# Normalised tokens split before they are turned, and turned by one DMA a batch instead of TensorE

## The diff under test

From the third batch on xn is split before it is transposed. ScalarE and VectorE read xn in SBUF, gathering the even and the odd features, and write both pieces into x_pieces. One transposing DMA, which SyncE issues in slot `TOKENS[b] + 2`, turns the eight 128x128 blocks of 16-bit values into xT_both, which holds xT_hi and xT_lo. TensorE's four transposes of these batches are gone; the latent product and the first gate and up product of a batch wait for the DMA. The first two batches stay as they were. So that the new tile fits, pT shares its memory with the tiles of the packed weights and scales, pk and sc, which are read only early.

```diff
@@ -135,8 +135,10 @@
         zero = sb("zero", [P, 1])
         rstd = sb("rstd", [P, TT])
         xn = sb("xn", [P, TT, D])
-        xT_hi = sb("xT_hi", [P, 3, KT, S], F16)
-        xT_lo = sb("xT_lo", [P, 3, KT, S], F16)
+
+        x_pieces = sb("x_pieces", [P, 2, KT, TT, P], F16)
+        xT_both = sb("xT_both", [P, 3, 2, KT, S], F16)
+        xT_hi, xT_lo = xT_both[:, :, 0], xT_both[:, :, 1]
 
         A_WQ, A_WKV, A_WK, A_WV, A_WO, A_END = 0, 512, 768, 1024, 1280, 1792
         aw = sb("aw", [P, A_END])
@@ -157,7 +159,6 @@
         probs = sb("probs", [P, PROBS, 3 * P])
 
         p_pieces = sb("p_pieces", [P, PAIRS, 2, 2 * 3 * P], F16)
-        pT = sb("pT", [P, KEPT, 2 * 3, P], F16)
         rowsum = sb("rowsum", [P, 2, TT, H])
         rrow = sb("rrow", [P, TT, H])
 
@@ -172,8 +173,11 @@
         i_lo = sb("i_lo", [P, 4, S], F16)
         ffn = sb("ffn", [P, 3, TT * D])
         o_sb = sb("o_sb", [P, TT * D])
-        pk = sb("pk", [P, IN_FLIGHT, 3 * S], I32)
-        sc = sb("sc", [P, IN_FLIGHT, 3 * S])
+
+        shared = sb("shared", [P, 6 * 3 * S])
+        pk = shared[:, 0:9 * S].bitcast(I32).rearrange("p (c n) -> p c n", n=3 * S)
+        sc = shared[:, 9 * S:18 * S].rearrange("p (c n) -> p c n", n=3 * S)
+        pT = shared[:, 0:12 * S].bitcast(F16).rearrange("p (h c q) -> p h c q", h=KEPT, q=P)
 
         sc_rows, give = sc[0:SPREAD * P // 16, SPREAD - 1, :], spread[0:SPREAD * P // 16, 0:SPREAD * P]
         moved = sb("moved", [P, 2, 3 * S], I32)
@@ -207,6 +211,7 @@
         x_loaded, res_loaded = [sem("x_loaded0"), sem("x_loaded1")], sem("res_loaded")
         bn_done, aggr_done, stats_ready = sem("bn_done"), sem("aggr_done"), sem("stats_ready")
         rstd_done, xn_ready = sem("rstd_done"), sem("xn_ready")
+        xT_loaded = [sem("xT_loaded0"), sem("xT_loaded1")]
         x_transposed, x_hi_done, x_split = sem("x_transposed"), sem("x_hi_done"), sem("x_split")
         lat_done, lat_hi_done, lat_split = sem("lat_done"), sem("lat_hi_done"), sem("lat_split")
         q_done, q_hi_done, q_split = sem("q_done"), sem("q_hi_done"), sem("q_split")
@@ -291,6 +296,15 @@
                 sp.dma_start_transpose(pT[:, h % KEPT:h % KEPT + 2, :, :].rearrange("p h c q -> p (h c) q"),
                                        p_pieces[:, m % PAIRS].rearrange("p h n -> p (h n)")).then_inc(pT_loaded[m % PAIRS], 16)
 
+            def transpose_tokens(b):
+
+                sp.wait_ge(x_split, b + 1)
+                if b > 2:
+                    sp.wait_ge(gu_done, last_step(b - 3) + 1)
+                    sp.wait_ge(q_done, b - 2)
+                sp.dma_start_transpose(xT_both[:, b % 3].rearrange("p a t (c s) -> p (a t c) s", c=TT),
+                                       x_pieces[:, :, :, :, :].rearrange("p a t c d -> p (a t c d)")).then_inc(xT_loaded[b % 2], 16)
+
             def load_residual(b):
                 if b > 0:
                     sp.wait_ge(ffn_done, b)
@@ -307,6 +321,8 @@
                 if n in (4, 7, 11):
                     load_chunk({4: 5, 7: 6, 11: 7}[n])
                 for b in range(B):
+                    if b > 1 and n == TOKENS[b] + 2:
+                        transpose_tokens(b)
                     if b > 1 and n == TOKENS[b - 2] + 2:
                         load_tokens(b)
                     if n == {0: 24, 1: 35, 2: 40}.get(b, STEPS * b + 5):
@@ -358,7 +374,10 @@
 
                 pool.wait_ge(rstd_done, b + 1)
                 if b > 0:
-                    pool.wait_ge(x_transposed, b)
+                    if b < 3:
+                        pool.wait_ge(x_transposed, b)
+                    else:
+                        pool.wait_ge(x_split, b)
                 nc.gpsimd.tensor_scalar(xn[:, t, :], x_in[:, b % 2, t, :], nm[:, t:t + 1], rstd[:, t:t + 1],
                                         ALU.add, ALU.mult).then_inc(xn_ready, 1)
 
@@ -451,9 +470,12 @@
                 hi_piece(aw_hi[:, c0:c1], aw[:, c0:c1], UP, aw_hi_done)
 
             def tokens_hi(b):
-                if b > 2:
-                    act.wait_ge(gu_done, last_step(b - 3) + 1)
-                    act.wait_ge(q_done, b - 2)
+                if b > 1:
+                    if b > 2:
+                        act.wait_ge(xT_loaded[(b - 1) % 2], 16 * ((b - 1) // 2))
+                    act.wait_ge(xn_ready, TT * (b + 1))
+                    hi_piece(x_pieces[:, 0], xn[:, :, :].rearrange("p c (d t) -> p t c d", t=KT), 1.0, x_hi_done)
+                    return
                 act.wait_ge(x_transposed, b + 1)
                 hi_piece(xT_hi[:, b % 3], m[:, :].rearrange("p (t s) -> p t s", t=KT), 1.0, x_hi_done)
 
@@ -662,6 +684,10 @@
 
             def tokens_lo(b):
                 dve.wait_ge(x_hi_done, b + 1)
+                if b > 1:
+                    lo_piece(x_pieces[:, 1], xn[:, :, :].rearrange("p c (d t) -> p t c d", t=KT),
+                             x_pieces[:, 0], 1.0, x_split)
+                    return
                 lo_piece(xT_lo[:, b % 3], m[:, :].rearrange("p (t s) -> p t s", t=KT), xT_hi[:, b % 3], 1.0, x_split)
 
             def latent_lo(b):
@@ -882,7 +908,7 @@
 
             def m_free(n):
 
-                for done, uses in ((x_split, used(TOKENS, n)), (lat_split, used(LATENT, n)), (q_split, used(LATENT, n - QUERIES)),
+                for done, uses in ((x_split, used(TOKENS[:2], n)), (lat_split, used(LATENT, n)), (q_split, used(LATENT, n - QUERIES)),
                                    (k_split, used(LATENT, n - KEYS)), (v_split, 2 * used(LATENT, n - VALUES))):
                     if uses > 0:
                         pe.wait_ge(done, uses)
@@ -904,7 +930,14 @@
                         op = nc.tensor.transpose(m[:, S * t + P * tt:S * t + P * tt + P], xn[:, tt, t:D:KT], ident[:, :])
                 op.then_inc(x_transposed, 1)
 
+            def tokens_ready(b):
+                if b < 2:
+                    pe.wait_ge(x_split, b + 1)
+                else:
+                    pe.wait_ge(xT_loaded[b % 2], 16 * (b // 2))
+
             def latent(b):
+                tokens_ready(b)
                 if b == 0:
                     pe.wait_ge(aw_ready, 1)
                 m_free(LATENT[b])
@@ -951,7 +984,7 @@
             def gate_up(n):
                 b, i = STEP[n]
                 if i == 0:
-                    pe.wait_ge(x_split, b + 1)
+                    tokens_ready(b)
                 if b < 2:
                     pe.wait_ge(w_hi_done, i // 2 + 1)
                 if n > 2:
@@ -1060,7 +1093,7 @@
                 if n < STEPS * B:
                     attention_of(n)
                 for b in range(B):
-                    if b > 0 and n == TOKENS[b]:
+                    if b == 1 and n == TOKENS[b]:
                         transpose_tokens(b)
                     if n == LATENT[b]:
                         latent(b)
```

## The program it belongs to

```python
def _layernorm(x, axis=-1, eps=1e-05):
    m = jnp.mean(x, axis=axis, keepdims=True)
    v = jnp.var(x, axis=axis, keepdims=True)
    return (x - m) / jnp.sqrt(v + eps)
...
    def _L0_attn_ref(x, Wq, Wkv, Wk, Wv, Wo):
...
        q = (x @ Wq).reshape(B, S, H, hd)
        kv_latent = x @ Wkv
        k = (kv_latent @ Wk).reshape(B, S, H, hd)
        v = (kv_latent @ Wv).reshape(B, S, H, hd)
...
        mask = (ki <= qi) & ((qi - ki < WINDOW) | (ki < PERSIST))
        scores = jnp.einsum('bqhd,bkhd->bhqk', q, k) * scale
        scores = jnp.where(mask[None, None], scores, jnp.finfo(scores.dtype).min)
        attn = jax.nn.softmax(scores, axis=-1)
        out = jnp.einsum('bhqk,bkhd->bqhd', attn, v).reshape(B, S, D)
        return out @ Wo
...
        gate = jnp.einsum('th,nh->tn', xt, Wg)
        up = jnp.einsum('th,nh->tn', xt, Wu)
        gelu = jnp.tanh(0.7978845608028654 * (gate + 0.044715 * gate ** 3)) * gate * 0.5 + gate * 0.5
        inter = gelu * up
        out = jnp.einsum('tn,hn->th', inter, Wd)
...
    x = L0_attn_x
    xn = _layernorm(x, axis=-1)
    x = x + _L0_attn_ref(xn, ...) + _L0_ffn_ref(xn, ...)
    return x
```

## Where the time went without the edit

| | before |
|---|---|
| median of 3 runs, us | 729.45 (727.87 to 730.63) |
| profiled execution: its own time, us | 728.12 |
| profiled execution: span, us | 726.3 |
| mean granted clock of TensorE | 0.994 |
| busy us: PE, DVE, ACT, POOL | 699.3, 612.2, 592.4, 471.0 |
| share of 16 DMA engines, hardware queue | 65.7% |
| chain that ended last: PE, DVE, issue, POOL, ACT, DMA | 68%, 16%, 7%, 5%, 3%, 1% |

### Its profile

How to read it: one execution, slowest core, us unless ns; L and a number is a source line. 1 busy time by engine, 2 the same in 40 slices (tenths; PEclk the granted TensorE clock), 3 DMA queues, 4 the chain that set the end, 5 groups by cost and what they waited for, 6 DMA issues and landing times.

```text
span 726.3 us, 21738 instructions
## 1 busy us (share of the span) xinstructions
PE 699.3 (96%) x7404; PEld 590.4 (81%) x7404; DVE 612.2 (84%) x2253; ACT 592.4 (82%) x1938; POOL 471.0 (65%) x605
## 2 busy tenths in 40 slices
PE   6899999999999999999999999999999999999997
PEld 3678888878787888788888878888888887878886
DVE  8997389788989898889888898888888989888875
ACT  4545499888888898989888889888898988888962
POOL 4284457576767666676767666766586766666753
PEclk9899999999999999999999999999999999999999
DMA  5511449584967776688759676968677958777550
GB/s 176 176 44 39 123 102 200 126 181 102 211 128 172 148 188 129 146 159 184 152 105 218 145 158 135 183 142 173 138 170 120 209 103 174 128 173 146 89 118 15
DMA packets 247177, 103.97 MB, mean 143 GB/s; under 512 B 203780, under 2 KB 241156, under 8 KB 247068
## 3 DMA queue, kind: packets, MB, share of 16 engines
q1 hardware_dynamic: 247068, 102.60, 65.7%
HBM read 31.27 MB, written 20.97 MB: 72 GB/s over the span
## 4 chain that ended last, share of the span: by engine, by line
PE 68%; DVE 16%; issue 7%; POOL 5%; ACT 3%; DMA 1%; DVEq 0%; SPq 0%; POOLq 0%; ACTq 0%
PE gu L869 31%; PE acc L869 16%; PE so L869 5%; PE m L869 5%; PE so L1016 4%; PE r_ps L869 4%; DVE chain L759 3%; DVE probs L746 3%; DVE i_hi L779 2%; POOL i_lo L371 2%; DVE chain L753 2%; DVE inter L772 2%; POOL p_pieces L378 2%; ACT probs L507 1%; PE m L904 1%
## 5 line engine op out<-in xcount | busy, mean ns | idle before, releaser
L371 POOL TENSOR_TENSOR i_lo<-inter,i_hi 128x256 f16<-128x256 f32 x256 | 182.7, 714 | 236.2 <-DVE i_hi L779 195.0
L507 ACT ACTIVATE probs<-probs,nmax 128x128 f32<-128x128 f32 (+1 forms) x512 | 230.0, 450 | 63.7 <-DVE nmax L746 60.7
L869 PE MATMUL gu<-xT_hi,w_hi 128*128 128x256 f16 x1024 | 240.7, 275 | 6.0 <-DVE xT_lo L633 2.6
L869 PE MATMUL gu<-xT_lo,w_hi 128*128 128x256 f16 x1024 | 240.0, 275 | 0.0
L746 DVE CUSTOM_DVE_ANT_0 probs<-so,mask 128x128 f32<-128x128 f32 (+1 forms) x512 | 177.1, 352 | 74.3 <-PE so L869 67.1
L378 POOL TENSOR_TENSOR p_pieces<-probs,p_pieces 128x384 f16<-128x384 f32 x256 | 234.2, 917 | 5.3 <-ACT p_pieces L443 1.9
L869 PE MATMUL gu<-xT_hi,w_lo 128*128 128x256 f16 x1024 | 155.0, 274 | 0.0
L443 ACT ACTIVATE p_pieces<-probs 128x384 f16<-128x384 f32 x256 | 131.4, 513 | 3.9 <-ACT probs L507 0.4
L869 PE MATMUL acc<-w_hi,i_hi 128*128 128x256 f16 x480 | 130.9, 273 | 1.2 <-POOL i_lo L371 0.9
L869 PE MATMUL acc<-w_hi,i_lo 128*128 128x256 f16 x480 | 130.8, 273 | 0.0
L869 PE MATMUL acc<-w_lo,i_hi 128*128 128x256 f16 x480 | 130.8, 273 | 0.0
(11 more groups left out here) (93 smaller groups left out, 949.3 us busy)
## 6 DMA issues: line engine op xcount, KB each, us to landing
q_rows<-q_pieces SPq DMA_DIRECT2D x16, 512.0 KB, 3.4
k_rows<-k_pieces SPq DMA_DIRECT2D x32, 256.0 KB, 3.3
q_stack<-q_rows SPq DMA_DIRECT2D x16, 512.0 KB, 4.7
k_stack<-k_rows SPq DMA_DIRECT2D x32, 256.0 KB, 4.2
x_in<-x SPq DMA_DIRECT2D x16, 256.0 KB, 3.2
x_res<-x SPq DMA_DIRECT2D x16, 256.0 KB, 4.0
out<-o_sb SPq DMA_DIRECT2D x15, 256.0 KB, 3.0
pk<-packed SPq DMA_DIRECT2D x8, 384.0 KB, 4.6
```

The costliest lines, as they stand in the source:

```text
L371: nc.gpsimd.tensor_tensor(i_lo[:, n % 4, :], inter[:, n % 3, :], i_hi[:, n % 4, :], ALU.subtract).then_inc(i_split, 1)
L507: op = nc.scalar.activation(probs[:, h % PROBS, c0:c1], probs[:, h % PROBS, c0:c1], ACT.Exp, bias=nmax[:, h % 4, t:t + 1], scale=-1.0, acc ...
L869: op = nc.tensor.matmul(out_, w, moving, start=begin and j == 0, stop=end and j == len(terms) - 1, skip_group_check=loose)
```

## Forecast, written ahead of the run

The prediction took TensorE to set the pace in the late stretch; 729.45 us less 6 saved plus about 10 lost gave 733.5 us, stated as 733 us, range 725.5 to 739.

## On the chip

The edit cost 1.4% of the run time.

The changed kernel takes 738.26 us (median of 4 runs, 734.82 to 740.07) against 728.66 us for the kernel before (4 runs, 727.10 to 730.63). The ratio is 1.0135, with a 95% interval of 1.0114 to 1.0156: slower by 1.35%. The profiled execution's own time is 740.07 us, its span 737.7 us against 726.3 before.

What follows compares the result with a forecast made beforehand.

Steps and rivals of the forecast that it cites:

- What is saved: Four TensorE transposes per batch, 0.48 to 0.68 us on the chain, removed in fourteen batches: 6 us counted.
- Where it is lost: Latent products of batches 13, 14 and 15, two, three and two slots after the transposes' old place; elsewhere the trip is hidden.
- How long the stands are: TensorE waiting for the tokens' DMA: 3.5 to 4 us in batches 13 and 15, 2 to 3 in 14; about 10 together.
- What the sum left out: TensorE behind the three stands: the forecast added only their length, about 10 us, and no term for a slower clock.

## Afterwards

### Why the prediction was right on direction and wrong on size

The forecast was 733 us, 0.5% slower; measured were 738.26 us, 1.35% slower. Taken one by one:

**What is saved.** The prediction took 0.48 us for the four transposes of a batch on TensorE, counted 6.7 us for fourteen batches and took off a fifth for slots bound elsewhere. It wrote 6 us, though 6.7 less a fifth is 5.4. Over the stretch of the eleven batches that have time for the DMA the traces show 5.0 us gained. With the DMA kept for those eleven alone the kernel took 722.83 us, against 727.93 for the kernel before in the same series, 0.66% less. In the kernel before the transposes of the last three batches took 0.68, 0.48 and 0.68 us. That makes 6.8 us saved in all, so this step holds roughly.

**Where it is lost.** The prediction expected TensorE to stand at the latent product of the last three batches alone, which follows two or three slots behind the tokens. This was right and is shown: with these three put back on TensorE, or their tokens normalised 8 to 13 slots earlier, no such stand is left and the kernel is 0.66% and 0.57% faster than before the change.

**How long the stands are.** The prediction put about 10 us for the three: 3.5 to 4 us for batches 13 and 15, 2 to 3 for batch 14. They are 3.27, 2.68 and 4.16 us, 10.1 in all. That the sum came out is luck, as two of its parts were too long and one too short. The DMA of 1,024 columns landed 3.3 and 3.1 us after its issue in batches 13 and 15, where the prediction had scaled it up from a head pair's 3.8 us with 768 columns to 4.5 to 5 us. But the issue itself came 1.0 and 0.6 us after the end of the split, as SyncE issues in order. In batch 14, with a slot more, this made the longest stand: the split was done at 584.86 us, but a head pair that waited for GpSimd and the store of an output stood ahead, and the issue came at 589.19. With the tokens' DMA put first in its slot of the queue that stand is gone and the kernel took 728.73 us, 9.5 less, of which 7.2 us are the stand of batch 14 and the slow clock behind it. The Trainium skill, "VectorE: DVE Perf Modes", section "The three transpose paths", lists 390 ns on TensorE and 1,309 ns by DMA for a 128x128 block of 16 bits. The traces agree on which is longer, at other sizes: 0.48 to 0.68 us for four 32-bit blocks on TensorE, 3.1 to 5.1 us from issue to landing for eight blocks of 16 bits by DMA.

**What the sum left out.** This is the step that failed: the loss was put at the length of the stands, with TensorE at its usual speed behind them. But behind each the granted clock fell to half. Behind the longest the twelve gate and up products of a slot (tile gu) took 2.56 us for 1.31, and its six down products (tile acc) 1.28 us for 0.66. Added up from the chain, slow pieces less their usual length, this is 1.8 us behind batch 13, 3.0 behind 14 and 1.8 behind 15: 6.6 us. With the stands filled by products that nobody reads, the clock stayed at full speed and the time fell from 738.26 to 733.04 us, by 5.2 us, though TensorE waited for the same DMAs. The mean granted clock over the 6.7 us behind the longest stand was 0.55, and 1.00 in the same place with the stand filled. By the Trainium skill, "TensorE: Matmul & The Clock Gate", section "Part 1: The HAM clock gate (the "warmup" mystery)", TensorE runs at 1.2 or 2.4 GHz according to how busy it has been of late; the traces agree with this.

**The sum as it is.** Saved 5.0 in eleven batches and 1.8 in the last three; lost 10.1 in the stands and 6.6 by the clock: +9.9 us. The medians differ by 9.6. The profiled spans differ by 11.4, of which 1.4 us arise in the start-up, where runs scatter. Without the clock the same sum is +3.3 us, close to the forecast.

The main cause of the slowdown is thus the round trip of the tokens through SyncE's queue in the last three batches, whose latent product comes too soon for it: 10.1 us of idle TensorE and 5 to 7 us of halved clock behind it, against 6.8 us saved.

### What to carry to other kernels

When work moves from a busy engine to a DMA, list for each iteration the distance from the source's last write to the first use, and look for the shortest ones: here eleven of fourteen iterations gained 0.5 us each and three lost 4 to 7 us each. The distance counts from the issue, and SyncE, which issues in order, issues a DMA only when everything ahead of it has had its own wait: here 4.3 us after the data was ready. Put an urgent DMA ahead of one that still waits. Price a stand of TensorE at its length and the slow clock behind it, which here added two thirds to it.

### What the runs showed that I had not expected

With the tokens' DMA put first in its slot of the queue TensorE stood for 2.06 us in batch 15, and this was already followed by a halved clock: the twelve gate and up products took 2.08 us and the six down products 1.28 us right behind it. An idle time of 1.3 us late in the span, which all the kernels have, was followed by none.

A transposing DMA of 1,024 columns held SyncE's queue for 1.30 us and landed 3.6 us after its issue in the median (3.1 to 5.1); one of 768 columns took 1.44 and 3.8 us (3.6 to 6.5). Between these two sizes the trip did not grow with the number of columns.

Reading every second 32-bit value of SBUF cost little beside reading a PSUM bank in order: 0.66 against 0.60 us on ScalarE and 0.68 against 0.68 us on VectorE for 128x512.
